# The dense work of a graph kernel's middle stage in another order: c2 ahead of x on TensorE, the second half a slot later on VectorE, the root at the slot's end on ScalarE

## The chip, the cores and the metric

The kernel runs on one core of a Trainium2 chip. The metric is the time of one execution on the device in microseconds (us). Before the change it is 1136.94 us, the median of 3 runs (1135.56 to 1139.68).

## What is computed

A graph network of two layers, a residual sum and a layer norm, over 100,000 rows `x` of 96 numbers and 25,000 edges (`src`, `dst`, 32 attributes each), the edges sorted by `dst`. All is float32. Cut to what matters:

```python
def conv(x, src, dst, edge_attr, W_msg, W_edge, W_root, b):
    msg = x[src] @ W_msg + edge_attr @ W_edge
    agg = segment_max(msg, dst, num_segments=50000)
    agg = where(isneginf(agg), 0.0, agg)
    return agg + x @ W_root + b
c1 = leaky_relu(conv(x,  src, dst, edge_attr, W1_msg, W1_edge, W1_root, b1))
c2 = leaky_relu(conv(c1, src, dst, edge_attr, W2_msg, W2_edge, W2_root, b2))
out = layernorm(x + c2)
```

A row that no edge points to needs only the dense part: `layernorm(x + leaky(leaky(x @ W1_root + b1) @ W2_root + b2))`. The kernel computes that for all rows, and then overwrites the rows that edges point to.

## The kernel before

The rows are cut into C = 98 chunks of 1,024 (8 blocks of 128 rows, in two halves, h = 0 and h = 1, of 512 rows), the edges into G = 49 groups of 512. Each engine runs a loop over slots s, written out by hand, and what an engine does in a slot is in the order of its source lines. Semaphores are the only link between engines. There are three stages:

- the first, slots 0 to 48: one chunk and one group of edges per slot (first layer of the edges);
- the middle, slots 49 to 98 (with two or so slots in which it runs out): the chunks 49 to 97 alone, beside gathers on GpSimd of rows of the table that the first stage wrote (4 gathers of 128 rows for each of 49 groups), whose results SyncE stores to `agg_src`;
- the last, from slot 98 on (u = s - 98): second layer of the edges, one group per slot. GpSimd writes the finished rows out by indirect DMAs, 4 for each group. It begins with them only when every dense chunk's store has landed and the first group is normalised.

In the middle stage a chunk c goes through these steps, named as in the code and the trace:

- `load_dense(c)` on SyncE (tile XT, three buffers). It waits until x of chunk c-3 is turned, both halves.
- `h1_half(c, h)` on TensorE (into bank p_h for h=0, p_src for h=1), then `h1_half` on ScalarE (tile H): for h=0 a Relu whose linear rest is folded into the weights, for h=1 bias alone, after which VectorE's leaky step on H is needed.
- `c2_half(c, h)` on TensorE: for h=0 16 multiplications (XT by w12x and H by wr2x, into p_c), for h=1 four on H by wr2 (into p_row); the trace counts each float32 multiplication twice. Then on ScalarE a scaled copy (tile C), then on VectorE the maximum of the two.
- `x_half(c, h)` on TensorE: four transposes of XT, into p_x for h=0 and p_dst for h=1. It waits until the sum Y that last read its bank is made.
- on VectorE `y_half` (tile Y, the sum of x and C), `stats_half` (tile ST, 4 instructions), `mean_var_of` (tile MV, 8), and, after ScalarE's root `std_of` (tile SD), `rstd_of` (tiles RS, then NM).
- `normalise`: 7 of a chunk's 8 blocks on ScalarE, one on VectorE (tile YN). Then `store_dense(c)` on SyncE (`out_rows<-YN`).

VectorE's order in a slot before: C, Y of chunk s-1's half 0; rstd of chunk s-2; ST of half 0; normalise of chunk s-2; leaky of H for chunk s's half 1; C, Y, ST of chunk s-1's half 1; MV of chunk s-1. SyncE's order in a middle slot: load_dense(s+2), store_agg(s-52), store_dense(s-3). Slots 49 and 50 also carry the last two groups' targets (d = 47, 48): `turn_targets`, `root_of_targets` on TensorE, XDT on ScalarE, HD on VectorE.

Of the kernel before, what the change touches and what calls it, by code (L numbers as in the profile page):

```python
# [5 lines left out]
N, E, D, DE = 100000, 25000, 96, 32  # L6
# [3 lines left out]
G = -(-E // GE)  # L10
EP = G * GE
R = 8
CN = P * R
C = -(-(N + 1) // CN)
# [27 lines left out]
def build(nc, xrows, xcols, ea_t, src_q, dst_q, dst_next_q, src_flat, dst_b, dst_prev_b, dst_shift_b,  # L42
          w1_msg, w1_edge, w1_root, b1, w2_msg, w2_edge, w2_root, b2, out):
    with ExitStack() as ctx:
# [417 lines left out]
        def _(pe):  # L462
# [121 lines left out]
            for s in range(S2 + G + 1):  # L584
                d, u = s - LAG, s - S2
                if s < G:
                    turn_sources(s)
                    h1_half(s, 0)
                    look_up(s, 0)
                    if s:  # L590
                        x_half(s - 1, 1)
                    message(s)
                    h1_half(s, 1)
                    if d >= 0:
                        turn_targets(d)
                    c2_half(s, 0)
                    pe.matmul(p_src[0:D, :], wr1[0:D, :], XS[0:D, s % 2, :], start=True, stop=True).then_inc(root_mm, 1)
                    look_up(s, 1)
                    if d >= 0:
                        root_of_targets(d)  # L600
                    x_half(s, 0)
                    turn_rows(s)
                    c2_half(s, 1)
                elif s <= C:
                    if s == G:
                        x_half(s - 1, 1)
                        pe.wait_ge(root_act, G)
                        pe.wait_ge(row_ready, G)
                        pe.wait_ge(wr2x_set, 1)
                    if s < C:  # L610
                        h1_half(s, 0)
                    if d < G:
                        turn_targets(d)
                    if s - 1 >= G:
                        if s - 1 == G + 1:
                            pe.wait_ge(hd_sum, G)
                        x_half(s - 1, 0)
                        c2_half(s - 1, 0)
                    if s < C:
                        h1_half(s, 1)  # L620
                    if d < G:
                        root_of_targets(d)
                    if s - 1 >= G:
                        x_half(s - 1, 1)
                        c2_half(s - 1, 1)
                if s == S2 - 1:
                    pe.wait_ge(le_counted, 2 * G)
                    pe.wait_ge(sg_counted, 2 * G)
                if u == 1:
                    pe.wait_ge(c2_leaky, 2 * C)  # L630
                    pe.wait_ge(y_sum, 2 * C)
                    pe.wait_ge(w2s_set, 1)
                if 0 <= u + 1 < G:
                    turn_agg(u + 1)
                if 0 <= u < G:
                    message2(u)
                if 0 <= u - 1 < G:
                    c2_targets(u - 1)

        @block.scalar  # L640
        def _(act):
# [29 lines left out]
            def std_of(c):  # L671
                act.wait_ge(mean_var, c + 1)
                if c >= NLN:
                    act.wait_ge(rstd, c - NLN + 1)
                act.activation(SD[:, c % NLN, :], MV[:, c % NLN, :, 1], ACT.Sqrt, bias=epsc[:]).then_inc(std, 1)
# [73 lines left out]
            for s in range(S2 + G + 4):  # L749
                d, u = s - LAG, s - S2  # L750
                if s < G:
                    sources(s)
                    h1_half(s, 0)
                    signs(s, 0)
                    if s >= 2:
                        normalise(s - 2, HR, R)
                    if d >= 0:
                        targets(d)
                    h1_half(s, 1)
                    c2_half(s, 0)  # L760
                    roots(s)
                    if s:
                        std_of(s - 1)
                    signs(s, 1)
                    if s:
                        normalise(s - 1, 0, HR)
                    c2_half(s, 1)
                    rows(s)
                elif s <= C + 2:
                    if G <= s - 3:  # L770
                        normalise(s - 3, 2, 3, ACT_ROWS)
                    if s - 2 in (G - 2, G - 1):
                        normalise(s - 2, HR, R)
                    if s < C:
                        h1_half(s, 0)
                    if d < G:
                        targets(d)
                    if G <= s - 3:
                        normalise(s - 3, 3, ACT_ROWS, ACT_ROWS)
                    if s == G:  # L780
                        std_of(G - 1)
                    if G <= s - 2 < C:
                        std_of(s - 2)
                    if G <= s - 1 < C:
                        c2_half(s - 1, 0)
                    if s < C:
                        h1_half(s, 1)
                    if s == G:
                        normalise(G - 1, 0, HR)
                    if G <= s - 2 < C:  # L790
                        normalise(s - 2, 0, 2, ACT_ROWS)
                    if G <= s - 1 < C:
                        c2_half(s - 1, 1)
                if 0 <= u - 2 < G:
                    c2e(u - 2)
                if 0 <= u - 3 < G:
                    std_e_of(u - 3)
                if 0 <= u < G:
                    relu_targets(u)
                if 0 <= u - 3 < G:  # L800
                    normalise_e(u - 3)

        @block.vector
        def _(dve):
# [209 lines left out]
            for s in range(S2 + G + 4):  # L1014
                d, u = s - LAG, s - S2
                if s < G:
                    h1_half(s, 0)
                    if s:
                        stats_half(s - 1, 1)
                    scan1(s)  # L1020
                    counts(s, 0)
                    if s:
                        mean_var_of(s - 1)
                    c2_half(s, 0)
                    h1_half(s, 1)
                    if s:
                        rstd_of(s - 1)
                    if s + 1 < G:
                        reach(s + 1)
                    if d >= 0:  # L1030
                        targets(d)
                    counts(s, 1)
                    if s == 0:
                        chain(dve.tensor_tensor(outf[:], dsti[:], dstn[:], ALU.is_equal))
                        dve.scalar_tensor_tensor(out=outi[:], in0=outf[:], scalar=float(1 << 20), in1=dsti[:],
                                                 op0=ALU.mult, op1=ALU.add).then_inc(outi_set, 1)
                        dve.wait_ge(w12_set, 1)
                        dve.wait_ge(weights_in, 128)
                        dve.tensor_copy(wr2x[0:D, :], wr2[0:D, :])
                        dve.tensor_copy(w12x[0:D, :], w12[0:D, :])  # L1040
                        dve.tensor_tensor(wr2x[D:D + 1, :], wr2[D:D + 1, :], w12[D:D + 1, :], ALU.add)\
                           .then_inc(wr2x_set, 1)
                    y_half(s, 0)
                    c2_half(s, 1)
                    stats_half(s, 0)
                    y_half(s, 1)
                elif s <= C + 1:
                    if s == G:
                        dve.wait_ge(outi_set, 1)
                        where_from()  # L1050
                        stats_half(G - 1, 1)
                        mean_var_of(G - 1)
                    if G <= s - 1 < C:
                        c2_half(s - 1, 0)
                        y_half(s - 1, 0)
                    if s == G:
                        rstd_of(G - 1)
                    if G <= s - 2:
                        rstd_of(s - 2)
                    if d < G:  # L1060
                        targets(d)
                    if G <= s - 1 < C:
                        stats_half(s - 1, 0)
                    if G <= s - 2:
                        normalise(s - 2)
                    if s < C:
                        dve.wait_ge(h1_act, 2 * s + 2)
                        leaky(H1[0:D, (2 * s + 1) % NH1, :]).then_inc(h1_leaky, 1)
                    if G <= s - 1 < C:
                        c2_half(s - 1, 1)  # L1070
                        y_half(s - 1, 1)
                        stats_half(s - 1, 1)
                        mean_var_of(s - 1)
                if 0 <= u + 1 < G:
                    add_agg(u + 1)
                if 0 <= u - 3 < G:
# [59 lines left out]
```

## Time and profile before

| | |
|---|---|
| median of 3 runs | 1136.94 us (1135.56 to 1139.68) |
| profiled execution | 1135.68 us |
| its span | 1133.9 us |
| PE (TensorE) busy | 972.8 us, 86% |
| DVE (VectorE) busy | 968.6 us, 85% |
| ACT (ScalarE) busy | 805.5 us, 71% |
| POOL (GpSimd) busy | 799.6 us, 71% |
| mean DMA rate | 196 GB/s |

A stretch of a trace is read here by engine: when an instruction starts, how long it lasts, and, in brackets, how long its engine was idle before it and what ended that. Starts matter more than lengths: an engine begins an instruction a little before the one ahead of it has ended, by an amount that depends on whether it needs its result. L12 is line 12 of the code.

### The profile page before, as it was taken

What the parts mean: (1) busy time and instruction counts of PE and PEld (TensorE: products, weight loads), DVE (VectorE), ACT (ScalarE), POOL (GpSimd) and SP (SyncE); (2) the same over time, 40 slices, a digit from 0 to 9 for tenths busy, and PEclk for the clock granted to TensorE, in tenths of its full rate; (3) what the DMA queues carried; (4) which work ended last, traced back from release to release, by engine and by line L of the source; (5) the groups of instructions that cost most, each with busy time, mean ns of one, the idle gap of its engine ahead of it and who ended that gap; (6) DMA issues with size and microseconds to landing.
All of it is one profiled execution on the core that took longest, in us unless ns stands there. A gap on an engine that the chain in (4) does not pass through costs nothing.

```text
span 1133.9 us, 23802 instructions
## 1 busy us (share of the span) xinstructions
PE 972.8 (86%) x5883; PEld 707.4 (62%) x5883; DVE 968.6 (85%) x3762; ACT 805.5 (71%) x2163; POOL 799.6 (71%) x792
## 2 busy tenths in 40 slices
PE   1999999889799989898888888888869999999980
PEld 0566666555565555565666665656548888888870
DVE  5999999889798888898888888888888989988880
ACT  1899999778698878797677777777764555555451
POOL 6777777777777777776666666666633777777775
PEclk9999999999999989999999999999999999999995
DMA  5688888778787777775656666666656676766740
GB/s 155 175 241 246 240 241 236 212 214 220 210 229 213 222 200 212 228 220 148 184 176 203 184 194 182 196 178 199 185 178 218 180 201 184 208 192 194 200 123 25
DMA packets 117977, 222.40 MB, mean 196 GB/s; under 512 B 25968, under 2 KB 46390, under 8 KB 117842
## 3 DMA queue, kind: packets, MB, share of 16 engines
q1 hardware_dynamic: 92754, 184.17, 53.0%
q0 software_dynamic: 25088, 36.72, 14.5%
q8 instruction: 50, 0.82, 0.3%
q14 instruction: 85, 0.70, 0.2%
HBM read 135.65 MB, written 87.00 MB: 196 GB/s over the span
## 4 chain that ended last, share of the span: by engine, by line
DVE 27%; issue 26%; POOL 24%; DMA 11%; PE 6%; ACT 4%; POOLq 1%; SPq 1%; DVEq 0%; ACTq 0%
POOL YE L416 11%; POOL XG L416 9%; DVE ST L864 6%; DMA YE<-in_xrows,dsti 5%; DVE C L847 5%; POOL out_rows L454 5%; DVE Y L856 3%; DVE MV L872 3%; DMA HD<-z_dst 3%; ACT C L669 2%; DMA out_rows<-OUTR,outi 2%; DVE H L839 2%; DVE SC L916 2%; DMA XA<-agg_src 2%; ACT OUTR L745 1%
## 5 line engine op out<-in xcount | busy, mean ns | idle before, releaser
L690 ACT ACTIVATE YN<-Y,NM,RS 128x96 f32<-128x96 f32 x735 | 288.6, 462 | 54.4 <-DVE NM L881 54.3
L416 POOL DMA_INDIRECT XG<-table,aggi x196 | 197.6, 1008 | 111.2 <-DMA agg_src<-XG 58.3
L454 POOL DMA_INDIRECT out_rows<-OUTR,outi x196 | 198.5, 1013 | 91.6 <-issue 55.3
L416 POOL DMA_INDIRECT YE<-in_xrows,dsti x196 | 202.3, 1032 | 59.7 <-issue 59.1
L416 POOL DMA_INDIRECT XG<-in_xrows,srci x196 | 200.1, 1021 | 62.2 <-issue 55.2
L476 PE MATMUL p_h<-XT,wr 128*96 128x512 f32 x294 | 151.3, 596 | 0.0
L864 DVE BATCH_NORM_STATS2 ST<-Y 128x6 f32<-128x96 f32 x784 | 143.6, 245 | 2.0 <-issue 0.3
L847 DVE TENSOR_TENSOR C<-p_c,C 128x384 f32<-128x384 f32 x147 | 80.3, 546 | 65.8 <-ACT C L669 65.7
L484 PEld LDWEIGHTS p_x<-ident,XT 96*128 96x128 f32 x592 | 59.7, 142 | 122.2 <-issue 119.2
L916 DVE TENSOR_TENSOR_SCAN SC<-RUN,SC,p_msg 96x512 f32<-96x512 f32 x96 | 121.3, 1264 | 0.4 <-PE p_msg L568 0.4
L484 PE MATMUL p_x<-ident,XT 96*128 96x96 f32 x592 | 75.7, 250 | 49.9 <-DVE Y L856 49.6
L504 PE MATMUL p_c<-wr,H 128*128 128x96 f32 x784 | 106.3, 280 | 0.3 <-DVE H L839 0.3
L839 DVE SCALAR_TENSOR_TENSOR H<-H 96x512 f32<-96x512 f32 x147 | 99.9, 680 | 4.5 <-ACT H L663 4.5
L735 ACT ACTIVATE HDR<-HD 96x512 f32<-96x512 f32 x49 | 30.9, 630 | 100.6 <-DMA HD<-z_dst 97.1
L504 PEld LDWEIGHTS p_c<-wr,H 128*128 128x128 f32 x784 | 100.8, 200 | 1.9 <-issue 1.8
L745 ACT ACTIVATE OUTR<-YE,NME,RSE 128x96 f32<-128x96 f32 x196 | 75.0, 453 | 14.0 <-DMA out_rows<-OUTR,outi 13.8
L856 DVE TENSOR_TENSOR Y<-p_x,C 128x384 f32<-128x384 f32 x148 | 81.3, 550 | 3.9 <-PE p_x L484 1.9
L681 ACT ACTIVATE junk_a<-p_look,nsrcf 128x196 f32<-128x196 f32 x196 | 80.0, 414 | 0.0
L669 ACT ACTIVATE C<-p_c 128x384 f32<-128x384 f32 x147 | 70.1, 477 | 9.8 <-PE p_c L504 7.6
L501 PE MATMUL p_c<-w12x,XT 128*128 128x96 f32 x392 | 76.4, 277 | 0.0
L502 PE MATMUL p_c<-wr2x,H 128*128 128x96 f32 x392 | 76.3, 276 | 0.0
L905 DVE TENSOR_SCALAR_CACHE_REDUCE junk_v<-p_look,srcf 128x196 f32<-128x196 f32 x196 | 73.2, 410 | 0.3 <-ACT junk_a L681 0.3
(131 smaller groups left out, 2372.5 us busy)
## 6 DMA issues: line engine op xcount, KB each, us to landing
XT<-in_xcols SPq DMA_DIRECT2D x98, 384.0 KB
out_rows<-YN SPq DMA_DIRECT2D x98, 384.0 KB
RUN<-same_run SPq DMA_DIRECT2D x98, 192.0 KB, 3.8
SB<-in_src_flat SPq DMA_DIRECT2D x49, 256.0 KB, 4.5
root_src<-RT SPq DMA_DIRECT2D x49, 192.0 KB
table<-ROW SPq DMA_DIRECT2D x49, 192.0 KB, 3.8
z_dst<-HD SPq DMA_DIRECT2D x49, 192.0 KB, 4.1
agg_src<-XG SPq DMA_DIRECT2D x49, 192.0 KB, 4.1
```

Of the source, the lines that this page charges most:

```text
L416: pool.indirect_dma_start(out=to, out_offset=None, in_=rows, in_offset=bass.IndirectOffsetOnAxis(ap=idx, axis=0), bounds_check=bound, oob_ ...
L454: pool.indirect_dma_start(out=out, out_offset=bass.IndirectOffsetOnAxis(ap=outi[:, t:t + 1], axis=0), in_=OUTR[:, g % NOUT, t % Q, :], in_ ...
L476: pe.matmul(h1_bank(c, h)[0:D, :], wr1[:], XT[:, c % NXT, h * HN:(h + 1) * HN], start=True, stop=True)\
L484: last = pe.transpose(x_bank(c, h)[:, r * D:(r + 1) * D], XT[0:D, c % NXT, h * HN + r * P:h * HN + (r + 1) * P], ident[0:D, 0:D])
L504: last = pe.matmul(to, part, wr2[:], start=True, stop=True)
L669: act.activation(C2[:, h, :, :], rows4(c2_bank(c, h)), ACT.Copy, scale=SLOPE).then_inc(c2_act, 1)
L690: last = act.activation(YN[:, c % NYN, r, :], Y[:, c % NY, r, :], ACT.Identity, bias=NM[:, c % NLN, r:r + 1], scale=RS[:, c % NLN, r:r + 1])
L839: return dve.scalar_tensor_tensor(out=t, in0=t, scalar=SLOPE, in1=t, op0=ALU.mult, op1=ALU.max)
L847: dve.tensor_tensor(C2[:, h, :, :], rows4(c2_bank(c, h)), C2[:, h, :, :], ALU.max).then_inc(c2_leaky, 1)
L856: dve.tensor_tensor(Y[:, c % NY, h * HR:(h + 1) * HR, :], rows4(x_bank(c, h)), C2[:, h, :, :], ALU.add)\
L864: last = dve.bn_stats(ST[:, c % 2, r, :], Y[:, c % NY, r, :])
L916: dve.tensor_tensor_scan(SC[0:D, e % NSC, :], RUN[:, e % 2, :], p_msg[0:D, :], start, ALU.min, ALU.max)\
```

## The change

Only orders change; no instruction is added or taken away, and no tile or bank. On TensorE each half of c2 goes ahead of the same half of x. On ScalarE a chunk's normalise is cut 4 + 3 blocks (before 2 + 1 + 4) and is all done in slot c+3, and `std_of` goes behind it. On VectorE half 1 of a chunk (C, Y, ST), its MV, its rstd and its block of normalise are done a slot later, and leaky of H one slot later too. One wait of the last stage's start is loosened by one count (`y_sum`).

```diff
@@ TensorE, slots 49 to 98
                     if s - 1 >= G:
-                        if s - 1 == G + 1:
-                            pe.wait_ge(hd_sum, G)
+                        c2_half(s - 1, 0)
                         x_half(s - 1, 0)
-                        c2_half(s - 1, 0)
                     if s < C:
                         h1_half(s, 1)
                     if d < G:
                         root_of_targets(d)
                     if s - 1 >= G:
+                        c2_half(s - 1, 1)
+                        if s - 1 == G + 1:
+                            pe.wait_ge(hd_sum, G)
                         x_half(s - 1, 1)
-                        c2_half(s - 1, 1)
...
                 if u == 1:
                     pe.wait_ge(c2_leaky, 2 * C)
-                    pe.wait_ge(y_sum, 2 * C)
+                    pe.wait_ge(y_sum, 2 * C - 1)
@@ ScalarE
-                    if G <= s - 3:
-                        normalise(s - 3, 2, 3, ACT_ROWS)
-                    if s - 2 in (G - 2, G - 1):
-                        normalise(s - 2, HR, R)
                     if s < C:
                         h1_half(s, 0)
                     if d < G:
                         targets(d)
                     if G <= s - 3:
-                        normalise(s - 3, 3, ACT_ROWS, ACT_ROWS)
-                    if s == G:
-                        std_of(G - 1)
-                    if G <= s - 2 < C:
-                        std_of(s - 2)
+                        normalise(s - 3, 0, 4, ACT_ROWS)
                     if G <= s - 1 < C:
                         c2_half(s - 1, 0)
                     if s < C:
                         h1_half(s, 1)
                     if s == G:
+                        std_of(G - 1)
+                    if s - 2 in (G - 2, G - 1):
+                        normalise(s - 2, HR, R)
+                    if s == G:
                         normalise(G - 1, 0, HR)
+                    if G <= s - 3:
+                        normalise(s - 3, 4, ACT_ROWS, ACT_ROWS)
                     if G <= s - 2 < C:
-                        normalise(s - 2, 0, 2, ACT_ROWS)
+                        std_of(s - 2)
                     if G <= s - 1 < C:
                         c2_half(s - 1, 1)
@@ VectorE
-                elif s <= C + 1:
+                elif s <= C + 2:
                     if s == G:
                         dve.wait_ge(outi_set, 1)
                         where_from()
                         stats_half(G - 1, 1)
                         mean_var_of(G - 1)
+                    if G <= s - 3:
+                        rstd_of(s - 3)
+                    if G <= s - 2 < C:
+                        c2_half(s - 2, 1)
+                        y_half(s - 2, 1)
+                        stats_half(s - 2, 1)
+                        mean_var_of(s - 2)
+                    if G <= s - 1 < C:
+                        dve.wait_ge(h1_act, 2 * s)
+                        leaky(H1[0:D, (2 * s - 1) % NH1, :]).then_inc(h1_leaky, 1)
+                    if d < G:
+                        targets(d)
+                    if s == G:
+                        rstd_of(G - 1)
+                    if G <= s - 3:
+                        normalise(s - 3)
                     if G <= s - 1 < C:
                         c2_half(s - 1, 0)
                         y_half(s - 1, 0)
-                    if s == G:
-                        rstd_of(G - 1)
-                    if G <= s - 2:
-                        rstd_of(s - 2)
-                    if d < G:
-                        targets(d)
-                    if G <= s - 1 < C:
                         stats_half(s - 1, 0)
-                    if G <= s - 2:
-                        normalise(s - 2)
-                    if s < C:
-                        dve.wait_ge(h1_act, 2 * s + 2)
-                        leaky(H1[0:D, (2 * s + 1) % NH1, :]).then_inc(h1_leaky, 1)
-                    if G <= s - 1 < C:
-                        c2_half(s - 1, 1)
-                        y_half(s - 1, 1)
-                        stats_half(s - 1, 1)
-                        mean_var_of(s - 1)
```

## Rows read from the trace of the kernel before

**Rows 1.** Busy time by stage: PE, PEld, DVE, ACT, POOL, clock, DMA share, GB/s.

```profile
600.00:660.00 60.00, 49.90 (x344) 36.65 (x343) 50.32 (x228) 45.87 (x115) 38.85 (x39) 1.00 0.65 194
```

**Rows 2.** Waits over the whole span: total us, times, longest us.

```profile
DVE C L847 <- ACT C L669: 66.1, 65, 4.5
PE p_x L484 <- DVE Y L856: 49.6, 48, 1.4
```

**Rows 3.** Timeline of one middle slot, VectorE: start us, length us, what.

```profile
644.67 0.56 DVE L847 TENSOR_TENSOR C<-p_c,C 128x384 f32<-128x384 f32 x1 [0.74 <-ACT C L669]
...
645.26 0.56 DVE L856 TENSOR_TENSOR Y<-p_x,C 128x384 f32<-128x384 f32 x1
645.73 0.19 DVE L879 RECIPROCAL RS<-SD 128x8 f32<-128x8 f32 x1
...
645.96 0.17 DVE L881 SCALAR_TENSOR_TENSOR NM<-MV,RS 128x8 f32<-128x8 f32 x1
...
646.04 0.73 DVE L864 BATCH_NORM_STATS2 ST<-Y 128x6 f32<-128x96 f32 x4
...
646.69 0.32 DVE L888 TENSOR_SCALAR YN<-Y,RS,NM 128x96 f32<-128x96 f32 x1
...
646.92 0.68 DVE L839 SCALAR_TENSOR_TENSOR H<-H 96x512 f32<-96x512 f32 x1
...
647.52 0.55 DVE L847 TENSOR_TENSOR C<-p_row,C 128x384 f32<-128x384 f32 x1
...
648.11 0.56 DVE L856 TENSOR_TENSOR Y<-p_dst,C 128x384 f32<-128x384 f32 x1
...
648.70 0.74 DVE L864 BATCH_NORM_STATS2 ST<-Y 128x6 f32<-128x96 f32 x4
...
649.54 0.64 DVE L872 BATCH_NORM_AGGREGATE MV<-ST 128x2 f32<-128x6 f32 x8
...
650.93 0.56 DVE L847 TENSOR_TENSOR C<-p_c,C 128x384 f32<-128x384 f32 x1 [0.75 <-ACT C L669]
```

**Rows 4.** Timeline of the same slot, ScalarE.

```profile
648.19 1.53 ACT L690 ACTIVATE YN<-Y,NM,RS 128x96 f32<-128x96 f32 x4
...
650.22 0.30 ACT L675 ACTIVATE SD<-MV,epsc 128x8 f32<-128x8 f32 x1 [0.49 <-DVE MV L872]
650.42 0.47 ACT L669 ACTIVATE C<-p_c 128x384 f32<-128x384 f32 x1
```

**Rows 5.** Timeline of TensorE in the one middle slot where it never waits.

```profile
546.90 0.39 PE L501 MATMUL p_c<-w12x,XT 128*128 128x96 f32 x2
...
548.69 1.02 PE L476 MATMUL p_src<-XT,wr 128*96 128x512 f32 x2
...
549.88 1.06 PE L504 MATMUL p_row<-wr,H 128*128 128x96 f32 x8
550.78 1.02 PE L476 MATMUL p_h<-XT,wr 128*96 128x512 f32 x2
```

**Rows 6.** Timeline of VectorE: C of half 0 for chunks 51 and 96.

```profile
550.61 0.56 DVE L847 TENSOR_TENSOR C<-p_c,C 128x384 f32<-128x384 f32 x1 [0.74 <-ACT C L669]
...
833.54 0.56 DVE L847 TENSOR_TENSOR C<-p_c,C 128x384 f32<-128x384 f32 x1 [0.74 <-ACT C L669]
```

**Rows 7.** Issue of a load of XT; h1 on it; a store's issues, KB, us to landing.

```profile
643.23 0.33 SPq L290 DMA_DIRECT2D XT<-in_xcols  x1
...
650.19 1.02 PE L476 MATMUL p_h<-XT,wr 128*96 128x512 f32 x2
...
agg_src<-XG SPq DMA_DIRECT2D x32, 192.0 KB, 4.1
```

**Rows 8.** Timeline of TensorE where the middle stage begins.

```profile
531.78 1.06 PE L540 MATMUL p_dst<-ident,YE 128*96 128x128 f32 x4 [2.99 <-DVE HD L924]
```

**Rows 9.** Timelines of SyncE and GpSimd where the last stage begins.

```profile
849.92 0.44 SPq L341 DMA_DIRECT2D XA<-agg_src  x1
...
866.69 1.02 POOL L454 DMA_INDIRECT out_rows<-OUTR,outi  x1 [31.69 <-ACT OUTR L745]
```

## The prediction

> **What bounds the kernel now.** First the busy times by stage. In the middle stage no engine is full: TensorE is busy 49.9 of 60 us, VectorE 50.3, ScalarE 45.9, GpSimd 38.9, the DMA engines 65%, at a full clock [rows 1]. So a ring of waits bounds it, not an engine, and the table of waits names the two halves of it: VectorE's C waits for ScalarE's C (66.1 us), and TensorE's x waits for VectorE's Y (49.6 us in 48 waits) [rows 2]. Then the timeline, which shows the ring closing. From 644.67 to the end of MV at 650.18 VectorE never pauses. Its next instruction, C of the next chunk's half 0, starts at 650.93, 0.75 us later [rows 3]. What lies in those 0.75 us is on ScalarE: its root SD starts at 650.22, 0.04 us after MV's end, and its C stands behind that root, from 650.42 to 650.89 [rows 4]. TensorE had that C's input ready for long; the copy was late only because a root that needs this slot's last VectorE result stood in front of it in ScalarE's order. So a slot is VectorE's 5.51 us of work plus a round trip of 0.75, 6.26 us. From chunk 51 to chunk 96 there are 45 slots in 282.93 us, 6.29 each [rows 6]; the 0.02 above 6.26 are a few isolated pauses, which I leave in.
>
> What follows hangs on this stage's end: GpSimd sits idle for 31.69 us until the last stage's first rows are ready at 866.69, and then writes almost without pause to the end [rows 9]. A microsecond won before that point is one won in the total.
>
> **The change, VectorE.** The same 11 steps in another order. I add their start-to-start distances from one slot [rows 3]. C to Y is 0.59 (0.59 for half 1), Y to ST 0.59 where it directly follows, ST to YN 0.65, ST to MV 0.84, RS to NM 0.23, NM to the next 0.08, YN to the next 0.23, H to the next 0.60. Two neighbours are new. Y of half 0 is now followed at once by its own ST, not by RS: 0.59 in place of the 0.47 that Y to RS took, because ST waits for Y (bounds 0.47 and 0.59; I take the second, the row of half 1 is the same pair). And MV is followed by H, which does not need it: between 0.54 (its length 0.64 less the overlap of 0.10 that ST and YN show, 0.74 against 0.65) and its full 0.64; I take 0.56. In the new order from RS: NM 0.23, C1 0.31, Y1 0.90, ST1 1.49, MV 2.33, H 2.89, YN 3.49, C0 3.72, Y0 4.31, ST0 4.90, next RS 5.56. I call a slot 5.57; everything below is counted from that RS, the digits 0 and 1 being the halves.
>
> The Trainium skill says otherwise of one of these distances: its page "VectorE: DVE Perf Modes", section "The DRAIN you can't avoid", states that chained Vector operations cost the same with a semaphore after each as without. The trace disagrees here by 0.12 us, for Y followed by what needs it against Y followed by RS. By the page the new order would cost what the old one's work does, 5.51.
>
> **TensorE.** The one slot in which it never waits gives its own length: c2_0 1.79, h1 with a transpose group 1.19, c2_1 0.90, so 1.79 + 1.19 + 0.90 + 1.19 = 5.07 [rows 5] (of each 1.19 I give the transposes 0.33; how it is split does not change the sum). In the new order c2_1 waits for H of its chunk, done at 2.89 + 0.68 = 3.57, so it starts at about 3.7 (0.14 later, as x after Y now does); x1 4.6; h1_0 4.95; c2_0 5.8; x0 7.6; h1_1 7.9 to 8.95; the next c2_1 is due at 3.7 + 5.57 = 9.3, when TensorE has been idle for 0.5. x no longer waits: Y0 and Y1 of the chunk before are made at 4.9 and 1.5. Putting x behind c2 therefore costs nothing as long as a slot is over 5.07. Its pause shrinks from 1.0 to 0.5 us a slot, so I see no reason for a lower clock than the full one of rows 1.
>
> **ScalarE.** h1_0 is done on TensorE at 5.97, which is 0.4 in this count: H0 0.4, four YN 1.0 (0.37 each by the 1.53 us of four [rows 4]), C0 2.5 to 2.9 (due at VectorE by 3.72), then H1, for which TensorE is ready at 8.95 - 5.57 = 3.4, three YN 4.0, SD 5.1 to 5.4, C1 5.3 to 5.75. VectorE wants SD for RS at 5.57 and C1 at 5.57 + 0.31 = 5.88. Both arrive first, by 0.2 and 0.1 us. This is the nearest ring, over two slots: h1_1 ends, H1, YN x3, SD, C1 (2.4 us), then VectorE's C1 to H and TensorE's c2_1 (3.4), then TensorE back to h1_1 (5.2): 11.0, or 5.5 a slot. The root is off the path: MV is done at 3.0, SD runs at 5.1.
>
> **SyncE and the DMAs.** load_dense(s+2) waits for x1, which is now last in TensorE's slot, 0.9 later behind c2_1; behind it in SyncE's queue stand store_agg and store_dense, which have slots to spare (GpSimd's gathers are 39 of 1.0 us in 60 us, four to a slot [rows 1], and it runs up to four groups ahead). How long a load of XT takes to land the trace does not say. Below: a store of half the size takes 4.1 us. Above: XT of chunk s+2 was issued at 643.23, the h1 that reads it started at 650.19 without waiting for it, so 6.96 us covered it [rows 7]. The new cover is from 5.15 to 10.5, 5.4 us, plus TensorE's idle 0.5. I take a landing nearer to 4.1, the row of a DMA in the same burst: no cost. At the upper bound the ring (landing 6.96, then 5.27 of TensorE's work to the next x1 but one) is 12.2 for two slots, 6.12 a slot.
>
> **The two ends.** At the start HD of group 47 no longer waits for RS of chunk 48, and TensorE's idle 2.99 us ahead of turn_targets(48) [rows 8] become about 2. Against that x1 of chunk 49 now waits for Y of its half 0, which stands behind HD of group 48. Carrying the orders forward gives chunk 51's C0 at about 548.2 in place of 550.61: 2.4 us won (bounds 0 and 4). At the far end the last half 1, MV and rstd come a slot later than they would have, among the last stage's scans, but the chain to the load of XA for group 3, which the last stage's start hangs on, is 16.4 us from chunk 96's C0 now [rows 6, 9] and 15.5 by my count: 0.9 won (bounds -3 and 3). The loosened wait is worth nothing: c2_leaky of the same half stands beside it. From 866.69 on nothing changes.
>
> **The sum.** 45 slots x (6.26 - 5.57) = 31.1, plus 2.4, plus 0.9: 34.4 us. The profiled execution took 1135.68 (span 1133.9 and 1.8 around it), 1.3 below the median, so 1101.3 for a run like it, and 1102 to 1102.5 as a median. I say 1102.
>
> **The rivals.**
> (a) Forecast: VectorE is the bound, a slot of 5.54 to 5.7, so 1098 to 1108. For it: every other ring that I find is under 5.57. Chance 0.55.
> (b) A wait costs VectorE nothing, a slot of 5.51 and with it 45 x 0.06 = 2.7 us less: 1099. This is the page's rule. Against it stands the 0.12 us of rows 3; for it, that the new neighbours have never been seen. 0.12.
> (c) A new wait takes part of the place of the old: SD or C1, which have 0.1 to 0.2 us, or a late XT. A slot of 5.7 to 6.12, 1108 to 1127, most likely in its lower half. 0.22.
> (d) A ring that I did not see keeps the slot at about 6.2 to 6.3: 1132 to 1139. 0.06.
> (e) Slower: XT's load. Shorter slots crowd the DMAs (194 GB/s would become 218), a load lands later, and TensorE waits for it every slot. The ring is (landing + 5.27) / 2, so it equals the old 6.26 at a landing of 7.3 us, and with the 3.3 us of the two ends it turns into a loss at 7.4. At 8.2 a slot is 6.74 and the time 1136 + 21 - 3 = 1154. Against it: no wait of TensorE for XT at all, with 6.96 of cover. 0.05.
>
> About 0.5% (5.7 us) is what a measurement of this kernel can tell from no change. Faster is (a), (b), (c): 0.89; the same is (d): 0.06; slower is (e): 0.05. The range leaves out (d), (e), the upper part of (c) and a little below: 1097 to 1120.
>
> **What would show it.** In the profile after, VectorE should be busy over 95% of the middle stage with no wait for ScalarE's C, C0 to C0 5.57 us; Y to ST 0.59 in both halves; TensorE idle 0.5 us a slot ahead of c2_1, put down to H on VectorE; SD starting about 2 us after MV's end, with nobody waiting; GpSimd's first write at about 832. A wait of TensorE for XT would speak for (e) or (c), one of VectorE for SD or C for (c), Y to ST at 0.47 for (b). I am wrong outright if C0 to C0 is over 6.1.

## The result, and the profile after

The changed kernel takes 1105.11 us (median of 4 runs, 1101.23 to 1108.13) against 1136.85 before: a ratio of 0.9705, with a 95% interval of 0.9683 to 0.9727. Forecast were 1102 us and a range of 1097 to 1120. The profiled execution took 1108.13 us, the slowest of the four; its span is 1106.3.

First the busy times of a stretch in the middle stage, in the columns of [rows 1]:

```profile
600.00:660.00 60.00, 56.04 (x389) 41.88 (x388) 56.32 (x257) 51.61 (x130) 44.66 (x44) 1.00 0.71 216
```

VectorE went from 50.32 to 56.32 us of 60, TensorE from 49.90 to 56.04, at the same full clock; the DMAs carry 216 GB/s in place of 194. Then one slot of VectorE's timeline, from one RS to the next, which answers to [rows 3]:

```profile
643.90 0.18 DVE L877 RECIPROCAL RS<-SD 128x8 f32<-128x8 f32 x1
644.12 0.17 DVE L879 SCALAR_TENSOR_TENSOR NM<-MV,RS 128x8 f32<-128x8 f32 x1
...
644.20 0.55 DVE L845 TENSOR_TENSOR C<-p_row,C 128x384 f32<-128x384 f32 x1
...
644.79 0.56 DVE L854 TENSOR_TENSOR Y<-p_dst,C 128x384 f32<-128x384 f32 x1
...
645.38 0.74 DVE L862 BATCH_NORM_STATS2 ST<-Y 128x6 f32<-128x96 f32 x4
...
646.23 0.64 DVE L870 BATCH_NORM_AGGREGATE MV<-ST 128x2 f32<-128x6 f32 x8
...
646.78 0.65 DVE L837 SCALAR_TENSOR_TENSOR H<-H 96x512 f32<-96x512 f32 x1
...
647.36 0.32 DVE L886 TENSOR_SCALAR YN<-Y,RS,NM 128x96 f32<-128x96 f32 x1
...
647.60 0.55 DVE L845 TENSOR_TENSOR C<-p_c,C 128x384 f32<-128x384 f32 x1
...
648.18 0.56 DVE L854 TENSOR_TENSOR Y<-p_x,C 128x384 f32<-128x384 f32 x1
...
648.84 0.74 DVE L862 BATCH_NORM_STATS2 ST<-Y 128x6 f32<-128x96 f32 x4
...
649.49 0.19 DVE L877 RECIPROCAL RS<-SD 128x8 f32<-128x8 f32 x1
```

No line has a bracket: the pause of 0.75 us is gone, and the slot is 5.59 us. Start less start gives the distances: 0.59 from Y to ST in half 1, as before, but 0.66 in half 0. The other engines in the same slots, from their timelines (SyncE's issue of XT the first of SP's two), and the DMA-side row of the same place:

```profile
642.26 1.17 ACT L690 ACTIVATE YN<-Y,NM,RS 128x96 f32<-128x96 f32 x3
...
643.33 0.29 ACT L675 ACTIVATE SD<-MV,epsc 128x8 f32<-128x8 f32 x1
...
643.45 0.33 SPq L290 DMA_DIRECT2D XT<-in_xcols  x1
643.52 0.47 ACT L669 ACTIVATE C<-p_row 128x384 f32<-128x384 f32 x1
...
647.58 1.10 PE L504 MATMUL p_row<-wr,H 128*128 128x96 f32 x8 [0.35 <-DVE H L837]
...
648.86 1.02 PE L476 MATMUL p_h<-XT,wr 128*96 128x512 f32 x2
```

SD ends at 643.62 for an RS at 643.90, C1 at 643.99 for a C at 644.20: neither is waited for, with 0.3 and 0.2 us to spare. TensorE waits once a slot, 0.35 us, ahead of c2 of half 1 and for H. The XT issued at 643.45 is read by the h1 at 648.86, 5.4 us later and without a wait. The far end, where the last stage begins, in answer to [rows 9]:

```profile
821.80 0.38 SPq L341 DMA_DIRECT2D XA<-agg_src  x1
...
837.65 1.44 POOL L454 DMA_INDIRECT out_rows<-OUTR,outi  x1 [27.07 <-ACT OUTR L745]
```

So the books, between landmarks that both traces have (the whole difference of the spans is 27.6 us):

| stretch | before | after | won |
|---|---|---|---|
| start to C of chunk 48, half 1 (nothing is changed there) | 523.95 | 527.43 | -3.5 |
| from there to C0 of chunk 51 | 26.66 | 24.75 | 1.9 |
| C0 of chunk 51 to C0 of chunk 96, 45 slots | 282.93 (6.287 each) | 252.49 (5.611 each) | 30.4 |
| to GpSimd's first write | 33.15 | 32.98 | 0.2 |
| to the end | 267.21 | 268.65 | -1.4 |

The change won 32.5 us. The first stage and the last one, which it doesn't touch, took 4.9 us more in this execution; over all the traces here the first landmark lies between 523.90 and 528.37 with the same code ahead of it, which is the spread of the runs. (The three traces with VectorE's old order have 523.90 to 525.90 there, the eight with a new one 524.74 to 528.37. Whether some of this belongs to the new programs is open.)

### The profile page after: what moved, and what is told of

It reads as the page before. It is cut to its first block, busy times and chain, and to the rows that moved or that the text cites. A ratio compares the mean times of both kernels' runs of the same rounds, so it can differ in the third digit from the quotient of the medians.

```text
span 1106.3 us, 23753 instructions
## 1 busy us (share of the span) xinstructions
PE 970.9 (88%) x5883; PEld 710.6 (64%) x5883; DVE 967.8 (87%) x3762; ACT 805.5 (73%) x2163; POOL 810.2 (73%) x792
## 4 chain that ended last, share of the span: by engine, by line
POOL 31%; issue 27%; DVE 15%; DMA 11%; PE 10%; ACT 3%; POOLq 1%; SPq 0%; DVEq 0%; ACTq 0%
POOL YE L416 13%; POOL XG L416 10%; POOL out_rows L454 8%; DMA YE<-in_xrows,dsti 6%; DVE ST L862 4%; DVE Y L854 2%; DVE C L845 2%; DMA out_rows<-OUTR,outi 2%; DVE MV L870 2%; PE p_row L504 2%; ACT YN L690 2%; PE p_c L502 1%; PE p_c L501 1%; PE p_src L476 1%; PE p_h L476 1%
## 5 line engine op out<-in xcount | busy, mean ns | idle before, releaser
L690 ACT ACTIVATE YN<-Y,NM,RS 128x96 f32<-128x96 f32 x735 | 283.3, 461 | 12.3 <-DVE NM L879 12.2
L416 POOL DMA_INDIRECT XG<-table,aggi x196 | 203.6, 1039 | 77.3 <-issue 69.4
L416 POOL DMA_INDIRECT YE<-in_xrows,dsti x196 | 204.7, 1044 | 59.7 <-issue 58.8
L845 DVE TENSOR_TENSOR C<-p_c,C 128x384 f32<-128x384 f32 x147 | 79.8, 543 | 31.4 <-ACT C L669 31.1
L504 PEld LDWEIGHTS p_row<-wr,H 128*128 128x128 f32 x392 | 48.4, 194 | 58.5 <-issue 58.5
L501 PEld LDWEIGHTS p_c<-w12x,XT 128*128 128x128 f32 x392 | 63.8, 194 | 23.9 <-issue 23.9
```

The lines of the kernel that those rows point to most:

```text
L416: pool.indirect_dma_start(out=to, out_offset=None, in_=rows, in_offset=bass.IndirectOffsetOnAxis(ap=idx, axis=0), bounds_check=bound, oob_ ...
L504: last = pe.matmul(to, part, wr2[:], start=True, stop=True)
L690: last = act.activation(YN[:, c % NYN, r, :], Y[:, c % NY, r, :], ACT.Identity, bias=NM[:, c % NLN, r:r + 1], scale=RS[:, c % NLN, r:r + 1])
L845: dve.tensor_tensor(C2[:, h, :, :], rows4(c2_bank(c, h)), C2[:, h, :, :], ALU.max).then_inc(c2_leaky, 1)
```

## Experiments

Theory 1 is that of the prediction: a slot before was VectorE's work and a round trip in which the copy C of half 0 stood behind the root on ScalarE. It leaves a question that the change, with three parts at once, can't answer: which part wins it?

**The root alone.** The kernel before, with two of ScalarE's steps swapped and nothing else:

```diff
-                    if G <= s - 2 < C:
-                        std_of(s - 2)
                     if G <= s - 1 < C:
                         c2_half(s - 1, 0)
+                    if G <= s - 2 < C:
+                        std_of(s - 2)
```

> The kernel before with one pair of ScalarE's steps swapped: std_of(s-2) behind c2_half(s-1, 0) in its middle slots. Theory 1 (the old slot is VectorE's work plus 0.75 us in which C of half 0 stands behind the root): the pause goes, and what is late next is the ring NM, YN x2, C1, YN, H, YN x4, C0 on ScalarE, then C, Y, RS on VectorE, which adds up to 5.48 us from the old rows, against 5.43 of VectorE's own distances. A slot of 5.5 and 1101 to 1106 us, as good as the whole change. Theory 2 (the gain needs half 1 a slot later on VectorE): the root, now behind C, makes RS late by its 0.3 us and more, and the slot stays over 6.0: 1125 to 1137 us.

Measured: 1104.29 us, ratio 0.9704 (0.9657 to 0.9751), the same as the whole change. 45 slots in 246.66 us are 5.48 each, C0 of chunk 51 at 551.69, that of chunk 96 at 798.35. Its timeline:

```profile
644.00 0.64 DVE L872 BATCH_NORM_AGGREGATE MV<-ST 128x2 f32<-128x6 f32 x8
644.08 0.47 ACT L669 ACTIVATE C<-p_c 128x384 f32<-128x384 f32 x1
...
644.58 0.56 DVE L847 TENSOR_TENSOR C<-p_c,C 128x384 f32<-128x384 f32 x1
...
644.67 0.30 ACT L675 ACTIVATE SD<-MV,epsc 128x8 f32<-128x8 f32 x1
...
645.88 0.17 DVE L881 SCALAR_TENSOR_TENSOR NM<-MV,RS 128x8 f32<-128x8 f32 x1
...
646.08 0.83 ACT L690 ACTIVATE YN<-Y,NM,RS 128x96 f32<-128x96 f32 x2 [0.53 <-DVE NM L881]
```

ScalarE's C no longer waits for MV; it runs beside it, and VectorE goes from MV to its own C in 0.58 us, where it took 1.39. SD starts when MV has ended, and RS, at 645.65, finds it done. Theory 1 holds, and theory 2 falls. The ring that it put at 5.48 us (NM, YN, C1, YN, H, YN, C0) closes in the trace: ScalarE's YN starts 0.03 us after NM has ended, and VectorE's C 0.03 us after ScalarE's. Most slots take 5.46 us; the 5.48 of the mean hold a few longer ones. That is only 0.03 above the 5.43 put for VectorE's own distances, so the two bounds are nearly one.

Two lines were worth what the whole change was, and a slot is even 0.13 us shorter. That is 5.8 us over 45 slots, of which the two ends take back 2.1 (25.79 and 34.00 us in place of 24.75 and 32.98). The medians are only 0.8 us apart, less than the runs of either kernel scatter, so which of the two is faster is not settled.

**TensorE's order alone.** The kernel before with this part of the change (the wait for `hd_sum` moves too, as in the change):

```diff
-                        x_half(s - 1, 0)
                         c2_half(s - 1, 0)
+                        x_half(s - 1, 0)
...
-                        x_half(s - 1, 1)
                         c2_half(s - 1, 1)
...
+                        x_half(s - 1, 1)
```

> The kernel before with TensorE's part of the change alone (c2 ahead of x, both halves). Theory 1 (TensorE has 1.0 us a slot to spare and its c2 waits for nobody): the slot stays 6.26, the time within 2 us of the kernel before. Theory 3 (c2 behind an x that waits for Y was part of the ring): the table of waits has 49.6 us of TensorE waiting there, so some 10 to 45 us less.

Measured: 1137.79 us, ratio 0.999 (0.9968 to 1.0013), 6.286 us a slot. The wait changed its name:

```profile
643.79 0.56 DVE L847 TENSOR_TENSOR C<-p_c,C 128x384 f32<-128x384 f32 x1 [0.74 <-ACT C L669]
...
644.40 0.46 PE L501 MATMUL p_c<-w12x,XT 128*128 128x96 f32 x2 [0.99 <-DVE C L847]
```

TensorE now waits 0.99 us for the bank that VectorE's C reads, where x waited 1.01 for Y. So the 49.6 us of [rows 2] were no cost: TensorE had time to spare, and x was only the place where it showed. Theory 3 falls here.

**TensorE's order undone.** The changed kernel with the reverse of that diff.

> The changed kernel with TensorE's part undone (x ahead of c2 again). Theory 1: x of half 0 finds Y of the chunk before made 0.4 us ahead, x of half 1 runs in the gap ahead of c2 and makes c2_1's slot end earlier; VectorE stays the bound at 5.6 us: 1103 to 1107, the same as the whole change. Theory 3: TensorE's order carries part of the gain, so over 1110.

Measured: 1107.00 us, ratio 0.9727 (0.969 to 0.9765), 5.609 us a slot against 5.611. At the start it is 2.4 us slower to chunk 51, at the far end 2.3 faster. The median is 1.9 us above that of the changed kernel, within the scatter of the runs: as forecast, the order is worth nothing in total.

**The root early again.** The changed kernel with the root back ahead of C:

```diff
+                    if G <= s - 2 < C:
+                        std_of(s - 2)
                     if G <= s - 1 < C:
                         c2_half(s - 1, 0)
...
-                    if G <= s - 2 < C:
-                        std_of(s - 2)
                     if G <= s - 1 < C:
                         c2_half(s - 1, 1)
```

> The changed kernel with ScalarE's root ahead of c2_half(s-1, 0) again, the rest as changed. By my count MV is done 2.97 us into VectorE's slot, SD would run 3.0 to 3.3, C 3.2 to 3.7, and VectorE wants it at 3.71: a slot of 5.60 to 5.64, 1104 to 1108 us. If the root's place on ScalarE is all that matters, whatever VectorE's order, then about 0.7 us a slot come back: 1130 or more.

Measured: 1110.12 us, ratio 0.9746 (0.9711 to 0.9781); 5.637 us a slot in the mean and 5.62 in most. The slot came out within the forecast, the time 2 us above it. In the trace the slots explain 1.2 us; its first stage ended 0.9 later than the changed kernel's and the far ends 0.3, and the rest of the 5 us between the medians is not settled, with intervals that overlap.

```profile
642.68 0.30 ACT L675 ACTIVATE SD<-MV,epsc 128x8 f32<-128x8 f32 x1 [0.48 <-DVE MV L870]
642.88 0.47 ACT L669 ACTIVATE C<-p_c 128x384 f32<-128x384 f32 x1
...
643.39 0.56 DVE L845 TENSOR_TENSOR C<-p_c,C 128x384 f32<-128x384 f32 x1
```

The same two steps in the same bad order, and the root waits for MV again, 0.48 us. But VectorE now has H and YN between MV and C0, and these cover the round trip but for some 0.02 us a slot. So there are two ways out, the consumer first on ScalarE or other work in between on VectorE, and either suffices (the second was run only with TensorE's new order and ScalarE's new cut of normalise beside it).

**The seven hundredths.** What makes Y to ST 0.66 in half 0 and 0.59 in half 1? `stats_half` has a wait more for h = 0:

```diff
-                if h == 0 and c >= 2:
+                if h == 0 and 2 <= c < G + 3:
                     dve.wait_ge(mean_var, c - 1)
                 dve.wait_ge(y_sum, c * 2 + h + 1)
```

> The changed kernel without the wait on mean_var ahead of ST of half 0 in the middle stage (from chunk 52 on); it is met long before, and the waits of rstd imply it. In the changed kernel Y to ST takes 0.66 us in half 0, with this second wait, and 0.59 in half 1, without. Theory W (each wait ahead of an instruction costs VectorE's sequencer some 0.07 us even when it is met, once nothing hides it): half 0 goes to 0.59, a slot from 5.60 to 5.53, about 3 us less in all. Theory X (the 0.07 come from the bank or the tile that half 0 reads): 0.66 and 5.60 stay.

Measured: 1102.4 us, ratio 0.9681 (0.9632 to 0.973), 5.546 us a slot, 2.9 us less over 45 slots. Y to ST:

```profile
641.99 0.56 DVE L854 TENSOR_TENSOR Y<-p_x,C 128x384 f32<-128x384 f32 x1
642.58 0.74 DVE L862 BATCH_NORM_STATS2 ST<-Y 128x6 f32<-128x96 f32 x4
```

The other way, a third wait that is always met:

```diff
                     dve.wait_ge(mean_var, c - 1)
+                if h == 0 and c >= G + 3:
+                    dve.wait_ge(stats, c * 2)
                 dve.wait_ge(y_sum, c * 2 + h + 1)
```

> The changed kernel with a third wait ahead of ST of half 0 in the middle stage (on stats, met long before). Theory W: Y to ST in half 0 goes from 0.66 to 0.73, a slot to 5.67. Theory X: 0.66 and 5.60 stay.

```profile
642.17 0.56 DVE L854 TENSOR_TENSOR Y<-p_x,C 128x384 f32<-128x384 f32 x1
642.86 0.74 DVE L864 BATCH_NORM_STATS2 ST<-Y 128x6 f32<-128x96 f32 x4
```

Measured: 0.69 us, 5.638 a slot, 1107.87 us in one run. A third wait costs 0.03, not 0.07. Theory X falls. Theory W is right that the met wait brings the 0.07, but not that every wait has this price, and the number of waits does not decide either. In the same kernel `y_half` has four waits for h = 0 (`c2_leaky`, `x_turned`, `y_ready`, `y_ready_v`) and two for h = 1, and Y starts 0.58 and 0.59 us after its C.

The records of VectorE's sequencer, which the views above leave out, show a difference. `stats_half` has the awaited semaphore, `y_sum`, written last. In half 0 a separate wait instruction for `y_sum` stands between Y and ST; it takes 0.02 us, and ST starts 0.10 us after the end of Y. With the third wait it takes 0.05, and ST starts 0.13 after that end. In half 1, and in the run with one wait less, there is no such instruction, and ST starts 0.035 after it. `y_half` has its awaited `c2_leaky` written first, and nothing stands between C and Y. `mean_var_of` is written like `stats_half` (`rstd`, then the awaited `stats`), and where MV follows its ST at once the same 0.10 us lie between them, in the kernel before too. So it may be the order of the waits that costs, and not the wait as such; no run here swaps them.

**Does VectorE's own work bound the changed kernel?** If it does, its short delays between a step and the next one that needs its result are worth filling. So the 11 steps were interleaved (`rstd_of` cut into `recip_of`, which makes RS, and `nm_of`, which makes NM; on ScalarE, not shown, 4 + 3 blocks became 3 + 4):

```diff
                     if G <= s - 3:
-                        rstd_of(s - 3)
+                        recip_of(s - 3)
                     if G <= s - 2 < C:
                         c2_half(s - 2, 1)
+                    if G <= s - 3:
+                        nm_of(s - 3)
+                    if G <= s - 2 < C:
                         y_half(s - 2, 1)
-                        stats_half(s - 2, 1)
-                        mean_var_of(s - 2)
                     if G <= s - 1 < C:
                         dve.wait_ge(h1_act, 2 * s)
                         leaky(H1[0:D, (2 * s - 1) % NH1, :]).then_inc(h1_leaky, 1)
+                    if G <= s - 2 < C:
+                        stats_half(s - 2, 1)
...
                         normalise(s - 3)
                     if G <= s - 1 < C:
                         c2_half(s - 1, 0)
+                    if G <= s - 2 < C:
+                        mean_var_of(s - 2)
+                    if G <= s - 1 < C:
                         y_half(s - 1, 0)
                         stats_half(s - 1, 0)
```

> The changed kernel with VectorE's steps interleaved so that few stand right behind what they need: RS, C1, NM, Y1, H, ST1, YN, C0, MV, Y0, ST0 (ScalarE's YN cut 3 + 4). The distance rule of the old rows (0.47 where C or Y is followed by what does not need it, 0.59 where it does; MV right behind its ST pays 0.19 more) gives VectorE 4.9 to 5.0 us a slot. Theory V (VectorE's own work is the bound of the changed kernel, and TensorE with 5.07 is next): a slot of 5.1 to 5.3, C0 to C0, 1083 to 1096 us; over 5.2 if GpSimd's gathers (four of 1.30) or the DMAs (232 GB/s at 5.2) hold it. Rival (something else than VectorE holds the changed kernel at 5.6, as the ring over h1, C1 and H that I put at 5.5): it stays above 5.5, over 1101.

Measured: 1082.88 us, ratio 0.9508 (0.9472 to 0.9544), 5.01 us in most slots and 5.08 in the mean: a little faster than forecast, and 22 us faster than the change. Theory V holds. Half a slot of VectorE, and the stage's busy times:

```profile
642.53 0.19 DVE L881 RECIPROCAL RS<-SD 128x8 f32<-128x8 f32 x1
642.70 0.56 DVE L845 TENSOR_TENSOR C<-p_row,C 128x384 f32<-128x384 f32 x1
643.18 0.15 DVE L885 SCALAR_TENSOR_TENSOR NM<-MV,RS 128x8 f32<-128x8 f32 x1
643.29 0.56 DVE L854 TENSOR_TENSOR Y<-p_dst,C 128x384 f32<-128x384 f32 x1
643.77 0.68 DVE L837 SCALAR_TENSOR_TENSOR H<-H 96x512 f32<-96x512 f32 x1
644.37 0.73 DVE L862 BATCH_NORM_STATS2 ST<-Y 128x6 f32<-128x96 f32 x4
```

```profile
600.00:660.00 60.00, 60.00 (x433) 47.79 (x433) 58.77 (x289) 57.69 (x144) 46.29 (x46) 1.00 0.80 233
```

Now TensorE is the bound: busy 60.00 of 60 us, with VectorE at 58.77 and ScalarE at 57.69 close behind. The gathers did not hold it, although four of them at 1.30 us each take 5.2 us, more than a slot: the first of them starts at 530.26, 19 us before C0 of chunk 51, and the last ends at 794.9, 17 us before GpSimd's first write. TensorE's waits in the 180 us from 600 on name one thing more:

```profile
PEld p_h L476 <- DMA XT<-in_xcols: 2.4, 2, 1.5
PE p_h L476 <- DMA XT<-in_xcols: 2.0, 2, 1.4
```

Twice TensorE does wait for a load of XT. Its cover, the time from a load's issue to the h1 that reads it, is down to 4.8 us.

**The load of XT.** As above, but TensorE turns x of half 1 ahead of c2 of half 1, so the load is issued earlier:

```diff
-                        c2_half(s - 1, 1)
                         if s - 1 == G + 1:
                             pe.wait_ge(hd_sum, G)
                         x_half(s - 1, 1)
+                        c2_half(s - 1, 1)
```

> As interleaved, but TensorE turns x of half 1 ahead of c2 of half 1, so SyncE's load of XT is issued some 0.9 us earlier. If a load of XT lands within 4.9 us of its issue (the cover that interleaved leaves it at a slot of 5.07), both have the same time, within 2 us. If XT's landing is what holds interleaved (TensorE idle ahead of h1 of half 0), this one is faster, by up to 0.4 us a slot, 18 us.

Measured: 1082.40 us, ratio 0.9504 (0.9467 to 0.954), 5.057 us a slot against 5.082. The cover is 5.7 us, the two waits for XT are gone, and there was no more than that to win. So a load of XT mostly lands within 4.8 us of its issue: in the interleaved kernel, at 230 to 233 GB/s, 30 of the 34 loads issued between 600 and 770 us were read 4.81 us after their issue without a wait.

**TensorE's order once more**, now that TensorE is the bound: x of half 0 ahead of c2 too, the order of the kernel before.

```diff
+                        x_half(s - 1, 0)
                         c2_half(s - 1, 0)
-                        x_half(s - 1, 0)
```

> As interleaved_x1, but x of half 0 ahead of c2 of half 0 too, so TensorE's order is that of the kernel before. In interleaved Y of half 0 ends 1.5 us before TensorE reaches the c2 that an x would stand ahead of; TensorE is now the bound at 5.01 to 5.04 us. Theory 1 (TensorE's order is worth nothing here either, since a steady TensorE can run later against VectorE: the ring Y0, x0, c2_0, C0, MV, Y0 is 4.5 us): 5.0 to 5.1 us a slot, 1080 to 1085. Theory 3 (once VectorE is off the bound, an x that waits for Y costs TensorE its wait, some 0.6 us by the trace of interleaved): 5.5 to 5.7 a slot, 1103 to 1112.

Measured: 1081.22 us, ratio 0.9489 (0.9452 to 0.9526), 5.088 us a slot. The slots are 0.03 us longer, 1.4 us in all, and the medians show no difference. From 600 to 780 us TensorE has no wait for Y: it runs later against VectorE, so that x finds its Y made. Theory 3 has fallen in all three places.

This profile is also the only one that gives a time from issue to landing for XT's loads, 4.3 us in the median:

```profile
XT<-in_xcols SPq DMA_DIRECT2D x98, 384.0 KB, 4.3
```

## Why the prediction was right, point by point

- *What bounds the kernel before*: right, and shown by the first experiment, in which that one order was turned around and the pause went.
- *VectorE's distances*: the slot was put at 5.57 and is 5.60. The one mis-sized term is Y0 to ST0, 0.59 forecast and 0.66 measured, because the pair of half 1 that I took it from has one wait less. With 0.66 the list gives 5.63; MV to H came out at 0.55 (0.56), H to YN at 0.58 (0.60), ST to RS at 0.65 (0.66 in the list). That these took back about half of the miss is luck. Rival (b) has a slip in its sum: with Y0 to ST0 at 0.47 the same list gives 5.44; 5.51 comes out only with MV at its full 0.64. The Trainium skill, "VectorE: DVE Perf Modes", "The DRAIN you can't avoid", has it that a semaphore after each of a chain of VectorE's operations costs nothing extra. The traces here disagree, by 0.59 against 0.47 and then by 0.66 against 0.59.
- *TensorE*: right that c2 ahead of x costs nothing and that its idle time would stand ahead of c2_1; its bracket is 0.35, and counted from starts, as the prediction counts, the pause is the 0.5 forecast (1.37 from h1_1 to c2_1, where TensorE without a wait takes 0.86). Its own length, put at 5.07, was 5.01 in the interleaved kernel, where it is full. What the forecast did not say is that the order gains nothing either, in any of three kernels.
- *ScalarE*: right. SD and C1 arrive 0.3 and 0.2 us before they are wanted, forecast 0.2 and 0.1.
- *SyncE and XT*: right. The cover of 5.4 us was enough, and 4.8 nearly so; the one median on record for a landing is 4.3, near the 4.1 that was taken; rival (e) needed over 7.4. Rival (c) too had no wait to show.
- *The two ends*: 1.9 and 0.2 us, forecast 2.4 and 0.9; HD of group 48 stood in the way as told, and TensorE's idle 2.99 us became 2.13. What the count left out is the clock. Behind this pause the granted clock is 0.50, the lower of its two levels: in both of the microseconds from 533 to 535 before, in all three from 535 to 538 after. C2_0 of chunk 49 so took 2.71 us before and 3.34 after, where 1.79 is its length at full clock. HD of group 48 and VectorE's C behind it wait for what TensorE does next. Of the far end's 0.7 no run shows where they went.
- *The sum*: 34.4 forecast, 32.5 found between landmarks, of which 30.4 (31.1 forecast) in the slots. In the medians it is 31.7. Rival (a), given 0.55, is what came, with a slot of 5.60 and 1105.11 us; nearly all of the gain lies in the 45 equal slots, as told.
- *The signs*: no wait for ScalarE's C, SD 2.1 us behind MV's end, and TensorE's pause put down to H came as told. Three did not. Y to ST is 0.59 in one half only. VectorE is busy 94% of the stage and not over 95, though it waits for nobody: the 0.03 to 0.11 us between a step and one that needs its result count as idle. GpSimd's first write is at 837.65 and not about 832, of which 3.5 us were lost before anything was changed.

What the prediction missed is not in its sum. It named one misplaced step on ScalarE as the cause, and then priced a change that reorders VectorE's eleven steps as if that were needed to cure it. It was not; and the new order pays for a pair (Y0, ST0) of which one step needs the other, where the old one had RS and NM in between.

## What to carry to other kernels

When several engines idle a little in every round, add up the ring and look for the one step in an in-order queue that waits for this round's last result while standing ahead of one whose input is long ready; swapping those two (one pair of lines) gave here 2.96%. An engine's wait in the table, even of 50 us, is a cost only if its work would be late without it: experiment with the smallest part of a reordering before taking all of it. And where an engine is full, its order still counts: filling the places right behind a result that is needed at once took a slot from 5.60 to 5.01 us with not one instruction less.

## What was not expected of the hardware

- A wait on VectorE that was met long before can still cost: Y to ST took 0.59, 0.66 and 0.69 us with one, two and three waits ahead of ST, the awaited one written last. Ahead of Y four waits cost no more than two (0.58 and 0.59 us from C), with the awaited one written first. A Y followed by a step that doesn't need it is followed after 0.47.
- In the interleaved kernel VectorE at 98% busy (58.77 of 60 us), ScalarE at 96% and TensorE at 100% ran together from 600 to 660 us at a granted clock of 1.00 and 233 GB/s. VectorE's C, Y and H took 0.52 to 0.56 and 0.68 us, in the kernel before 0.55 to 0.56 and 0.68, and no kind of instruction of VectorE or ScalarE, and no matrix multiplication of TensorE, grew by over 2% in the mean. GpSimd's gathers went from 1.00 to 1.03 us.
